# One turn per tile in the first mixture, products on 128 rows, and splat square sums from GpSimd

## The edit

In the first mixture each tile is turned once, into the bank that ScalarE copies; VectorE takes the high and low halves from that copy in SBUF, and does so after the router's hidden step. The logits, bias and splat output products run over 128 rows: r1 is filled with ones, wT with zeros, the rows of l_E behind the splats with ones and those of l_B with zeros and an equal share of the small constant. In the splat stage a token's sum of squares isn't computed from the turned tile: for a normalized token it is 128 times (1 - eps * rstd^2), so GpSimd makes the eps part from rstd and TensorE adds it through the identity, while the constant part goes in with the positions' squares. The value product has its own bank and follows the distances. Two fill products are dropped.

```diff
--- before.py
+++ after.py
...
-        r1 = sb("r1", [RH + 1, TOK])
+        r1 = sb("r1", [P, TOK])
...
-        gates, half_gates, wT = sb("gates", [P, TILES, Q]), sb("half_gates", [P, TILES, Q]), sb("wT", [Q, TOK])
+        gates, half_gates, wT = sb("gates", [P, TILES, Q]), sb("half_gates", [P, TILES, Q]), sb("wT", [P, TOK])
-        l_first = sb("l_first", [P, S + P])
...
-        p_sq, x2_scaled, inv_rows = (sb(n, [P, S]) for n in ("p_sq", "x2_scaled", "inv_rows"))
-        p_scaled, p2_scaled = l_moving[:, 0:S], l_first[:, 0:S]
+        p_sq0, p_sq, x2_scaled, eps_scaled, inv_rows = (
+            sb(n, [P, S]) for n in ("p_sq0", "p_sq", "x2_scaled", "eps_scaled", "inv_rows"))
+        p_scaled, p2_scaled = l_moving[:, 0:S], sb("p2_scaled", [P, S])[:, :]
-        l_xT, l_sq = h_of(1, 0), h_of(1, 1)
+        l_xT = h_of(1, 0)
+        l_x2 = sb("l_x2", [P, TILES, S])
-        l_v, l_E, l_B = sb("l_v", [P, TILES, P + 1]), sb("l_E", [S + 1, TOK]), sb("l_B", [S + 1, P + 1])
+        l_v, l_E, l_B = sb("l_v", [P, TILES, P + 1]), sb("l_E", [P, TOK]), sb("l_B", [P, P + 1])
...
-        l_dist, l_ET, l_out, l_sum = (y[0], y[1]), (z[0], SA), (z[1], y[2]), z[2]
+        l_dist, l_val, l_ET, l_out, l_sum = (y[0], y[1]), (z[1], y[2]), (z[0], SA), (z[1], y[2]), z[2]
         xh_T, xh_T_act, xh_T_dve = (SF, SA), (SA, z[0]), (SF, z[2])
...
             def setup():
 
                 pool.wait_ge(side_loaded, 16)
-                pool.tensor_tensor(p_sq[:, :], sp_("pT"), sp_("pT"), ALU.mult)
+                pool.tensor_tensor(p_sq0[:, :], sp_("pT"), sp_("pT"), ALU.mult).then_inc(pool_squares, 1)
+                pool.wait_ge(pool_squares, 1)
+                pool.tensor_scalar(p_sq[:, :], p_sq0[:, :], 1.0, None, ALU.add)
                 pool.tensor_tensor(amp2[:, :], sp_("amp", S), sp_("amp", S), ALU.mult)
                 for n, m in enumerate("kr"):
                     pool.tensor_scalar(one_minus[:, n:n + 1], sp_("mu_" + m), -1.0, 1.0, ALU.mult, ALU.add)
@@ -340,7 +344,8 @@
                 pool.tensor_tensor(p_scaled, sp_("pT"), inv_rows[:, :], ALU.mult)
                 pool.tensor_tensor(x2_scaled[:, :], nhalf[:, :], inv_rows[:, :], ALU.mult).then_inc(pool_setup, 1)
                 pool.wait_ge(pool_setup, 2)
-                pool.tensor_tensor(p2_scaled, p_sq[:, :], x2_scaled[:, :], ALU.mult).then_inc(pool_setup, 1)
+                pool.tensor_tensor(p2_scaled, p_sq[:, :], x2_scaled[:, :], ALU.mult)
+                pool.tensor_scalar(eps_scaled[:, :], x2_scaled[:, :], -EPS * P, None, ALU.mult).then_inc(pool_setup, 1)
...
+            def splat_norms():
+
+                for t in range(TILES):
+                    pool.wait_ge(tail_rstd, TILES * (LN_L - TAIL) + t + 1)
+                    pool.tensor_scalar(l_x2[:, t, :], eps_scaled[:, :], rstd[:, t:t + 1], rstd[:, t:t + 1],
+                                       ALU.mult, ALU.mult).then_inc(l_x2_made, 1)
+
             pool.iota(expert_no_i[:, :], pattern=[[1, E]], base=0, channel_multiplier=0).then_inc(pool_consts, 1)
             pool.wait_ge(dve_consts, 1)
             setup()
             state_space()
             setup_mixing()
+            splat_norms()
...
             def turned_split(f):
+
                 for t in range(TILES):
                     dve.wait_ge(ln_T, TILES * LN_MIX[f] + t + 1)
                     dve.tensor_copy(tile(xT_hi, t), xh_T_dve[t][:, 0:P]).then_inc(xT_hi_made, 1)
                 for t in range(TILES):
                     dve.wait_ge(xT_hi_made, TILES * f + t + 1)
                     dve.tensor_tensor(tile(xT_lo, t), xh_T_dve[t][:, 0:P], tile(xT_hi, t).bitcast(F32), ALU.subtract)\
+                        .then_inc(xT_split, 1)
+
+            def copied_split():
+
+                dve.wait_ge(xT_copied, TILES)
+                for t in range(TILES):
+                    dve.tensor_copy(tile(xT_hi, t), tile(xT, t)).then_inc(xT_hi_made, 1)
+                for t in range(TILES):
+                    dve.wait_ge(xT_hi_made, t + 1)
+                    dve.tensor_tensor(tile(xT_lo, t), tile(xT, t), tile(xT_hi, t).bitcast(F32), ALU.subtract)\
                         .then_inc(xT_split, 1)
...
-                dve.tensor_copy(wT[:, :], SA[0:Q, 0:TOK]).then_inc(wT_read, 1)
+                dve.tensor_copy(wT[0:Q, :], SA[0:Q, 0:TOK]).then_inc(wT_read, 1)
...
             def mixture_first():
                 norm(LN_MIX[0])
                 dve.wait_ge(early_loaded, 16)
-                turned_split(0)
                 router_hidden(0)
+                copied_split()
                 gate_top(0)
...
                 for t in range(TILES):
                     dve.wait_ge(ln_T, TILES * LN_L + t + 1)
                     dve.tensor_copy(tile(l_xT, t), xh_T_dve[t][:, 0:P]).then_inc(l_xT_made, 1)
-                    dve.wait_ge(l_xT_made, t + 1)
-                    dve.tensor_tensor(tile(l_sq, t), tile(l_xT, t), tile(l_xT, t), ALU.mult).then_inc(l_sq_made, 1)
 
                 for t, b in enumerate(l_dist):
                     dve.wait_ge(l_dt_mm, t + 1)
                     dve.tensor_scalar(l_dt[:, t * S:(t + 1) * S], b[:, 0:S], 0.0, None, ALU.min).then_inc(l_dt_made, 1)
-                    dve.tensor_copy(l_v[:, t, 0:P], b[:, S:S + P]).then_inc(l_v_made, 1)
+                for t, b in enumerate(l_val):
+                    dve.wait_ge(l_v_mm, t + 1)
+                    dve.tensor_copy(l_v[:, t, 0:P], b[:, 0:P]).then_inc(l_v_made, 1)
                 dve.wait_ge(l_B_mm, 1)
                 dve.tensor_copy(l_B[0:S, :], l_sum[0:S, 0:P + 1]).then_inc(l_B_made, 1)
...
             dve.memset(ones[:, :], 1.0).then_inc(ones_made, 1)
             dve.memset(ones_r[:, :].bitcast(F32), 1.0).then_inc(ones_made, 1)
             for ap, value in ((eps_col[:, :], EPS), (eps2_col[:, :], EPS * EPS), (nhalf[:, :], -0.5),
-                              (r1[RH:RH + 1, :], 1.0), (xn_pad[:, 0:1], 0.0), (xn_pad[:, TOK + 1:], 0.0), (xT_pad[:, 0:1], 0.0),
-                              (l_v[:, :, P], 1.0), (l_E[S:S + 1, :], 1.0), (l_B[S:S + 1, 0:P], 0.0),
-                              (l_B[S:S + 1, P:P + 1], EPS_ATTN), (l_first[:, S:S + P], 0.0), (gates[:, :, 0:1], 2.0)):
+                              (r1[:, :], 1.0), (xn_pad[:, 0:1], 0.0), (xn_pad[:, TOK + 1:], 0.0), (xT_pad[:, 0:1], 0.0),
+                              (l_v[:, :, P], 1.0), (l_E[S:P, :], 1.0), (l_B[S:P, 0:P], 0.0),
+                              (l_B[S:P, P:P + 1], EPS_ATTN / (P - S)), (gates[:, :, 0:1], 2.0), (wT[:, :], 0.0)):
                 last = dve.memset(ap, value)
...
             def logits(f):
                 pe.wait_ge(router_relu, f + 1)
-                pe.wait_ge(xT_split, TILES * (f + 1))
-                for t in range(TILES):
-                    last = pe.matmul(SF[:, t * E:(t + 1) * E], tile(r1, t), ep("wr2", RH + 1), start=True, stop=True)
+                if f:
+                    pe.wait_ge(xT_split, TILES * (f + 1))
+                for t in range(TILES):
+                    last = pe.matmul(SF[:, t * E:(t + 1) * E], tile(r1, t), ep("wr2"), start=True, stop=True)
                 last.then_inc(logits_mm, 1)
...
             def mixture_first():
-                turn(LN_MIX[0], (xh_T_act, xh_T_dve))
+                turn(LN_MIX[0], (xh_T_act,))
                 fill_clock(WARM["x"], y[0])
                 router(0)
...
                     if q in PLAIN_FIRST:
                         if j % 2 == 0:
                             wait_first(pe, q)
-                        if j == 2:
-                            pe.wait_ge(xT_split, TILES)
                         plain_first(j).then_inc(f_z, 1)
                     else:
                         pe.wait_ge(w1_split, FIRST_SPLITS.index(q) + 1)
+                        if q not in PLAIN_FIRST and q - 1 in PLAIN_FIRST:
+                            pe.wait_ge(xT_split, TILES)
                         split_first(j).then_inc(f_z, 1)
...
                         for t in range(TILES):
-                            last = pe.matmul(tile(SF, t), tile(wT, t), ep("bias2_rows", Q), start=True, stop=True)
+                            last = pe.matmul(tile(SF, t), tile(wT, t), ep("bias2_rows"), start=True, stop=True)
                         last.then_inc(f_bias_mm, 1)
...
                 keep_clock(WARM["l"], y[0])
                 pe.wait_ge(l_moving_made, 1)
                 for b in l_dist:
-                    pe.matmul(b[:, 0:S + P], ones[:, :], l_first[:, :], start=True, stop=False)
-                turn(LN_L, (xh_T_dve,))
-
-                for t, b in enumerate(l_dist):
+                    pe.matmul(b[:, 0:S], ones[:, :], p2_scaled, start=True, stop=False)
+
+                def turned(t):
+                    pe.wait_ge(ln_xh, TILES * LN_L + t + 1)
+                    pe.transpose(xh_T_dve[t][:, 0:P], tile(xh, t), ident).then_inc(ln_T, 1)
+
+                def norms(t):
+                    pe.wait_ge(l_x2_made, t + 1)
```

(27 more changed lines are left out.)

## The program it belongs to

```python
x = x + 0.5 * ffn0(layernorm(x))          # mixture of experts, the first one
x = x + state_space(layernorm(x))
x = x + 0.5 * ffn0(layernorm(x))          # the second one
x = x + 0.5 * channel_mixing(layernorm(x))
x = x + splats(layernorm(x))
x = x + 0.5 * channel_mixing(layernorm(x))

def ffn0(x):                              # C = 128, I = 512, E = 8
    logits = relu(x @ Wr1 + br1) @ Wr2 + br2        # Wr1 is 128 x 32
    ...                                   # weights w of the two best experts
    out = silu(x @ Ws1 + bs1) @ Ws2 + bs2
    for e in range(E):
        out = out + w[e] * (silu(x @ We1[e] + be1[e]) @ We2[e] + be2[e])
    return out

def splats(x):                            # 64 splats
    x2 = sum(x * x, axis=-1); p2 = sum(p * p, axis=-1)
    d2 = maximum(x2 + p2 - 2.0 * (x @ p.T), 0.0)
    gauss = amplitudes * exp(-0.5 * d2 / scales ** 2)
    attn = gauss @ gauss.T
    attn = attn / (sum(attn, axis=-1) + 1e-8)
    return attn @ (x @ Wv) @ Wo
```

## The kernel as it stood

| | |
|---|---|
| time, median of 3 runs | 102.02 us (101.84 to 102.1) |
| the profiled execution: time, span of its slowest core | 101.97 us, 100.2 us |
| spans of all cores | 99.4 to 100.2 us |
| TensorE matmul / weight load busy | 93.0 us / 87.0 us |
| VectorE, ScalarE, GpSimd busy | 73.8, 65.3, 7.5 us |
| chain that ended last: PE, DVE, ACT, issue | 84%, 8%, 3%, 2% |
| mean granted TensorE clock by core | 0.995 to 1.000 |

### One profiled run, no edit

The page is one execution under the profiler, slowest core; times in us unless marked ns, Lnnn a source line. Parts: engine busy times, 40 slices in busy tenths (PEclk is TensorE's granted clock), DMA queues, the critical chain, the costliest instruction groups (busy, mean ns, idle before and its releaser), DMA issues.

```text
span 100.2 us, 1969 instructions; the slowest of 8 cores (99.4 to 100.2 us)
## 1 busy us (share of the span) xinstructions
PE 93.0 (93%) x693; PEld 87.0 (87%) x693; DVE 73.8 (74%) x260; ACT 65.3 (65%) x142; POOL 7.5 (7%) x19
## 2 busy tenths in 40 slices
PE   5999999999999999999989999999999979878680
PEld 5997999999899998879978999999999958757470
DVE  5455767855498699867874995777999886883872
ACT  5156959645845681777447977877777658957760
POOL 1000000018000000038500000000000000000000
PEclk9999999999999999999999999999999999999998
DMA  2999999992000000000000000091000000000001
GB/s 62 152 263 309 314 319 331 339 335 92 0 3 7 0 0 0 0 0 7 0 0 0 0 3 7 13 292 65 0 0 0 7 0 0 0 0 0 0 3 52
DMA packets 2473, 7.45 MB, mean 74 GB/s; under 512 B 280, under 2 KB 800, under 8 KB 2336
## 3 DMA queue, kind: packets, MB, share of 16 engines
q1 hardware_dynamic: 2464, 7.33, 24.4%
HBM read 7.19 MB, written 0.14 MB: 73 GB/s over the span
## 4 chain that ended last, share of the span: by engine, by line
PE 84%; DVE 8%; ACT 3%; issue 2%; DVEq 0%
PE y L1041 15%; PE z L976 8%; PE z L978 8%; PE z L977 8%; PE y L963 5%; PE y L968 4%; PE z L984 4%; PE y L976 2%; PE y L977 2%; PE y L978 2%; DVE xh L538 2%; PE y L1136 2%; PE z L1071 1%; PE SA L999 1%; PE z L1206 1%
## 5 line engine op out<-in xcount | busy, mean ns | idle before, releaser
L400 ACT ACTIVATE hidden<-z,early_params 128x256 f32<-128x256 f32 x72 | 29.9, 471 | 14.3 <-PE z L978 13.4
L976 PE MATMUL z<-xT_hi,w_hi 128*128 128x256 f32 x64 | 19.1, 298 | 0.0
L978 PE MATMUL z<-xT_hi,w_lo 128*128 128x256 f32 x64 | 18.0, 281 | 0.0
L977 PE MATMUL z<-xT_lo,w_hi 128*128 128x256 f32 x64 | 18.0, 281 | 0.0
L1041 PE MATMUL y<-w_raw,hidden 128*128 128x128 f32 x136 | 16.6, 276 | 0.0
L1041 PEld LDWEIGHTS y<-w_raw,hidden 128*128 128x128 f32 x136 | 15.9, 192 | 0.2
L976 PEld LDWEIGHTS z<-xT_hi,w_hi 128*128 128x128 f32 x64 | 12.1, 189 | 0.2 <-issue 0.2
L977 PEld LDWEIGHTS z<-xT_lo,w_hi 128*128 128x128 f32 x64 | 12.1, 189 | 0.1
L978 PEld LDWEIGHTS z<-xT_hi,w_lo 128*128 128x128 f32 x64 | 12.1, 188 | 0.0
L715 DVE TENSOR_TENSOR h_lo<-hidden,h_hi 128x512 fp32r<-128x512 f32 x14 | 9.7, 690 | 2.0 <-ACT h_hi L428 1.8
L963 PE MATMUL y<-w_hi 128*128 128x256 f32 x54 | 7.8, 292 | 0.0
(11 more groups left out here) (244 smaller groups left out, 189.9 us busy)
## 6 DMA issues: line engine op xcount, KB each, us to landing
w_raw<-w SPq DMA_DIRECT2D x8, 512.0 KB, 10.7
side_params<-side SPq DMA_DIRECT2D x1, 1221.0 KB, 15.7
w_raw<-w SPq DMA_DIRECT2D x2, 256.0 KB, 5.2
w_bc<-w_rows SPq DMA_DIRECT2D x1, 512.0 KB, 4.4
w_bc<-w_rows SPq DMA_DIRECT2D x1, 384.0 KB, 5.0
early_params<-early SPq DMA_DIRECT2D x1, 171.0 KB, 2.5
x_res<-x SPq DMA_DIRECT2D x1, 128.0 KB, 2.8
out<-x_res SPq DMA_DIRECT2D x2, 64.0 KB, 1.5
```

What stands on the lines that cost most here:

```text
L400: last = act.activation(h_of(q, i + n2), z[j % Z_BANKS][:, n2 * TOK:(n2 + 1) * TOK], ACT.Silu, bias=bias1(q, i + n2))
L976: pe.matmul(dst, hi, m_hi, start=start, stop=False)
L977: pe.matmul(dst, hi, m_lo, start=False, stop=False)
L978: return pe.matmul(dst, lo, m_hi, start=False, stop=stop)
```

## Measured

Faster: a run takes 0.59% less time than it did.

The changed kernel takes 101.23 us (median of 7 runs, 101.15 to 101.48) where the kernel before took 101.84 us beside it (7 runs, 101.75 to 102.1): ratio 0.9941, 95% interval 0.9929 to 0.9953. That is 0.61 us less; 1.0 was forecast, within a range of 100.4 to 101.7. The profiled execution took 101.15 us and its slowest core spans 99.4 us; the cores span 98.5 to 99.4 us at a mean granted clock of 0.994 to 1.000, as before.

A forecast was written before the change was run, and what follows sets the result against it. The prediction took TensorE's chain to bound the start and first mixture, and TensorE's distance products with VectorE's clamps the splats. Start 0.35, 128 rows 0.35 and splats 0.3 make 1.0 us off 102.02: 101.0 us, range 100.4 to 101.7.

The forecast's parts named there:

- what the start saves moves all that follows: From wake-up matmuls to the first mixture's end, waits run almost wholly through TensorE, so savings before its first weight products carry on.
- TensorE's first products without a gap mean that the weights are there: Start of the first mixture: weights seem present since TensorE's first products have no gap; the loads' slack was not seen.
- the turn and a fill give 0.35 us: Start: without tile 0's second turn ScalarE's copy starts 0.21 us earlier; one late fill less saves about 0.16; together about 0.35.
- 128 rows: 0.1 us for each logits product and 0.15 for the bias: Two logits products and the bias product get shorter on full rows: 0.1 us allowed per logits product, 0.15 for bias, 0.35 together.
- Splats: 0.38 us at the clamp, 0.1 of it handed back: Splat stage: tile 1's clamp starts 0.38 us earlier; value products moved behind hand back perhaps 0.1; net 0.3 us.
- Nothing was expected in the last stage: The forecast sum has terms for the start, 128 rows and splats only, none for the last stage.
- The strongest way to the other side: Start or splats: fewer fills and smaller products lower TensorE's clock, or weights and GpSimd's sums come late; about 102.5 us; slower 0.06.

## Looking back

### Why the prediction was right, and where it was not

The time was forecast as 101.0 us in a range of 100.4 to 101.7, faster with a chance of 0.83; it fell from 101.84 to 101.23 us. The main cause is less work on TensorE's chain behind the start: products on 128 rows are worth 0.50 us there and the new splat stage 0.36. Of that 0.35 us was given back in the last stage by a hold of VectorE that came with its shorter instruction stream. The start gave 0.34 us in the two profiled executions, up to the point where the third weight set's landing sets the pace, but only 0.10 is left for it by the medians (101.84 - 0.50 - 0.36 + 0.35 = 101.33 against 101.23, with an interval of some 0.12 us to either side).

- **That what the start saves moves all that follows.** This step failed, and with it the reading that TensorE's first products without a gap mean that the weights are there. Even before the change VectorE waited 0.52 us for the third weight set ahead of splitting it. On all eight cores of the changed kernel the products with the second layer of the second weight set start 4.21 to 4.23 us behind the moment at which VectorE can begin to split the third, a distance that the landing of the weights sets; before the change it was 4.22 to 4.90, 4.55 on the mean. So only the 0.34 us of slack down to 4.21 could be gained, although the logits came 0.61 us earlier (0.11 of it because x landed earlier). On another chip, with the first-layer halves of three weight sets loaded first, the same kernel took 101.11 us where the kernel before took 102.33 on that chip (ratio 0.9882, against 0.9941 of the changed kernel on the first chip), and VectorE's first split began 1.0 us or more ahead of the kernels beside it.
- **That the turn and a fill give 0.35 us.** That the profiled executions show 0.34 at that place is luck. The prices, 0.21 us for the turn and 0.16 for a fill, were read on a core where TensorE made its turns at a lower speed, with 0.22 us for a turn's weight load, as five cores did; three had 0.14 to 0.16. From the first statistics of x to VectorE's router step those three took 3.57 to 3.59 us before, and at full speed it is at best 3.53 after, so there the turn and the fills are worth about 0.04 us; the five took 4.20 to 4.78, where cores at the lower speed take 3.77 to 4.11 after. The logits' product on 33 rows had held the first mixture as well: from the router step to the first maximum of the logits it took 1.40 us before and 1.18 after (1.37 on one core), and with the old turns and fills but 128 rows 1.21 on most. With the old turns, halves and fills put back alone, on a chip where the weights landed later, six of eight cores still showed that distance of 4.21 to 4.24 us, and the ratio to before was 0.9943, as that of the full change. With the old row counts put back alone, seven of eight cores showed 4.21 to 4.30 us too. Either way the loads were nearly reached, so the two gains don't add.
- **128 rows: 0.1 us for each logits product and 0.15 for the bias.** The mechanism was right, the size too small, since only the four instructions themselves were counted. The instructions behind them were stretched too: 16 products behind the bias took 1.98 us and now 1.79, the first product behind the second logits 0.32 and now 0.22. The stage with the bias fell by 0.30 us (16.12 to 15.83), the stretch with the second logits by 0.20; the 0.1 us of the first logits met the loads. With the old row counts alone put back, all these lengths came back on cores at the full clock. The Trainium skill, "TensorEngine Tiling (Array Packing)", section "Tiling Modes", says that changing the tiling mode drains TensorE. If a product on fewer rows is such a change of mode, which no run shows, the cost falls on both sides of it by that rule, and the trace agrees with the direction, 0.20 us at the product and 0.19 behind it; at the 65-row splat outputs nothing was saved (0.49 and 0.24 us in the chain before and after).
- **Splats: 0.38 us at the clamp, 0.1 of it handed back.** The gain was 0.36 us and nothing was handed back: from the clamp of tile 1 to the copy of the sum over tokens it is 1.49 us before and after, because the exponentials and turns take as long as the value products that moved behind. GpSimd's two pieces (0.98 us together) end before they are needed. With the old splat stage put back alone, which also took the hold away, the kernel took 101.84 us, and with the new one but without the hold 101.5.
- **Nothing was expected in the last stage.** Missed. VectorE's first gated product started 0.85 us behind the start of the value product instead of 0.50, on every core, though all that it waits for was there (ScalarE's gate had ended 0.38 us ahead of it, against 0.02 before the change). With two one-column memsets added to VectorE's idle setup it started at 0.50 again. The squares that left VectorE had made its stream two instructions shorter. The runs agree with something that happens at a fixed place in the stream and had been covered by a wait; what it is isn't shown.
- **Clock.** The strongest way to the other side, a fall of the granted clock through fewer fills, did not come: 0.994 to 1.000 after, 0.995 to 1.000 before.

That the sum fell within its range is in part luck, because its errors offset each other. By the medians the start gave 0.10 us instead of 0.35, the rows 0.50 instead of 0.35, the splats 0.36 instead of 0.30, and 0.35 was lost in the last stage, where nothing was expected. By the stages of the two profiled executions 0.85 us should be left (0.34 + 0.50 + 0.36 - 0.35) where the medians show 0.61; how much of that is the landing of the weights in the slowest core, and how much TensorE's speed in the turns, wasn't separated.

### What to carry to other kernels

A chain that runs through one engine without a gap doesn't tell the slack of the loads beside it; look at what other engines still wait for (here VectorE's 0.52 us for weights) before a saving is carried past that point, and order the loads by first use, in halves if need be. A product on few rows among full ones can cost as much again in the products behind it (9 and 33 rows did here, 65 did not), so fill the rows with zeros where the contents are free. Take prices in the start from a core where the engine runs at the speed that it will have, or from several cores. When an unchanged stage has grown by a fixed amount on every core, count the engine's instructions, and shift them by one or two in an idle stretch.

### What the runs showed of the hardware

- An engine can hold for 0.35 us with all its waits met: in the changed kernel at the 316th recorded instruction of VectorE, in all six runs with that instruction count (0.40 us at the lowered clock), and in none of the three with two more. In the six it is 0.425 us from the start of the 315th recorded instruction, a semaphore wait, to the start of the 316th, on every core and at both clocks. In the other three the 316th waits for ScalarE and starts 0.425 to 0.435 us behind the 315th in any case, so a hold of that length would not show there. The Trainium skill, "Runtime: NRT & Kernel Launch", section "Instruction fetch mechanics", says that an engine's instructions are fetched in blocks of 256 and that crossing a block's border is mostly hidden. That this is such a border is not shown here: no instruction packet in the trace falls on the hold.
- The wait that the profile names can be wrong in such a case: it put the hold down to a product into y that the instruction doesn't need.
- In one execution of one kernel TensorE made its first turns at two speeds, 0.22 us for a weight load on five cores and 0.14 to 0.16 on three, and the way from the first statistics to the router step took 4.20 to 4.78 us on the five and 3.57 to 3.59 on the three.
- TensorE's granted clock fell to 0.81 at 13.5 to 15.7 us in most cores of one chip, and the kernel before took 111.9 us there instead of 102. The Trainium skill, "TensorE: Matmul & The Clock Gate", section "Seeing it yourself", tells of a current limit that takes a die to 13/16 of the full clock once three of its cores run dense matmuls. The 0.81 of the trace agrees with that level. When it falls differs from what was measured: on the two other chips these kernels, on all eight cores, kept a mean granted clock of 0.98 to 1.00 in most executions.
